# Second attention: row maxima of two heads at once on row halves, with the stacks and the maxima's rows laid out for it

## The edit

The maxima get stacks of their own, QM and KM: two parts each of queries and keys in place of three (4 products, 32 rows, and 32 bias rows: 64 rows), with two heads above one another, one on rows 0 to 63 and one on rows 64 to 127. `max_pair` issues the matmuls of two heads one behind the other on these row halves, into two ring banks, and signals once. KS and QS stay for the scores, now in two stacks in place of three. The queries' positions are stored with the blocks of the two halves alternating, so the two rows of maxima each go in one transfer in place of four. TensorE issues the four score matmuls of a unit together, then a pair, the products with the values, and the other pair. The maxima are transposed and split behind chunk 3 in place of chunk 1.

```diff
@@ -1372,7 +1372,13 @@
 BROWS = PARTS * 2 * BT
 MROW = KROWS + BROWS
 KALL = MROW + 2
-STACKS = 3
+STACKS = 2
+
+MPARTS = 2
+MPRODUCTS = MPARTS * MPARTS * DH1
+MROWS = MPRODUCTS + MPARTS * 2 * BT
+MSTACK_DMAS, MSTACK_FIRST = 2 + 4 * MPARTS * MPARTS, 2
+ROW_AT = 3
 
 STACK_DMAS, STACK_FIRST = 19, 2
 PRS = 4
@@ -1391,7 +1397,7 @@
     def turn(c):
         if c < CHUNKS1:
             order.append(("max", c))
-        if c % 32 == 1 and 32 < c < CHUNKS1 + 2:
+        if c % 32 == ROW_AT and 32 < c < CHUNKS1 + 4:
             order.append(("row", c // 32 - 1))
 
     for c in range(4 * LEAD):
@@ -1419,6 +1425,7 @@
         "msplit mrows scored exped multiplied taken oturned inverted normed yturned yt yt_last out biased added "
         "logits table").split())
     z.stacks = [sem(f"at1_stacks{t}") for t in range(STACKS)]
+    z.mstacks = [sem(f"at1_mstacks{t}") for t in range(STACKS)]
     with ExitStack() as tmp:
         def sb(name, shape, dt=F32):
             return tmp.enter_context(nc.sbuf_tensor("at1_" + name, shape, dt))
@@ -1429,6 +1436,7 @@
         V = sb("V", [P, NT, D])
         Y = sb("Y", [P, NT, D])
         KS, QS = sb("KS", [P, STACKS, 4, SEQ], BF16), sb("QS", [P, STACKS, 4, SEQ], BF16)
+        KM, QM = sb("KM", [P, STACKS, 2, SEQ], BF16), sb("QM", [P, STACKS, 2, SEQ], BF16)
         FAC = sb("FAC", [P, H1, P])
         WP, HB = sb("WP", [P, D]), sb("HB", [P, D])
         VG = sb("VG", [P, 2, BT, 4, 32])
@@ -1463,15 +1471,26 @@
         def chunk(c):
 
             hs, k = c // 32, c % 32
-            return hs // 2, hs // 2 % STACKS, (k // 2) % 4, 4 * (hs % 2) + k // 8, k % 2
+            return hs // 2, hs // 2 % STACKS, (k // 4) % 2, 4 * (hs % 2) + k // 8, (k // 2) % 2
+
+        def queries(ap):
+
+            return ap.rearrange("p (i a n) -> p a i n", a=2, n=P)
+
+        def wide(ap):
+
+            return ap.rearrange("p (a i n) -> p a i n", a=2, n=P)
+
+        def parts(n, k):
+
+            return queries(SPL[:, n, k, :]) if n % 2 == 0 else wide(SPL[:, n, k, :])
 
         def maxima_rows(eng, hs, k):
 
             t, half = hs // 2 % STACKS, hs % 2
             eng.wait_ge(z.msplit, hs + 1)
-            for h in range(4):
-                eng.dma_start(QS[MROW + k:MROW + k + 1, t, h, half * BANK:(half + 1) * BANK].rearrange("o (i n) -> o i n", n=P),
-                              MR[4 * h:4 * h + 4, k, :]).then_inc(z.mrows, 16)
+            into = QS[MROW + k:MROW + k + 1, t, :, :].rearrange("o h (i a n) -> o (h i) a n", a=2, n=P)[:, :, half, :]
+            eng.dma_start(into, MR[:, k, :]).then_inc(z.mrows, 16)
 
         def diagonals(gu):
 
@@ -1504,31 +1523,64 @@
                                 row = PROWS * r + DH1 * (k if side == 0 else (k - r) % PARTS)
                                 sp.dma_start(into[row:row + DH1, t, :, :], SPL[q::QUADS, n, k, :]).then_inc(z.stacks[t], 16)
 
+                def max_first_rows(t):
+                    for h in range(2):
+                        at = 64 * h + MPRODUCTS
+                        sp.dma_start(QM[at:at + MROWS - MPRODUCTS, t, :, :].rearrange("r p n -> r (p n)"), g.i["c_max_qrows"]
+                                     ).then_inc(z.mstacks[t], 16)
+
+                def max_bias_rows(s):
+                    for h in range(2):
+                        at = 64 * h + MPRODUCTS
+                        sp.dma_start(KM[at:at + MROWS - MPRODUCTS, s % STACKS, :, :].rearrange("r p n -> r (p n)"),
+                                     g.i["c_max_krows"][s // 2, h]).then_inc(z.mstacks[s % STACKS], 16)
+
+                def max_part_rows(s):
+
+                    q, b, t = s // 2, s % 2, s % STACKS
+                    for k, ready in enumerate((y.high, y.mid)):
+                        for side, into in enumerate((QM, KM)):
+                            n = 2 * b + side
+                            sp.wait_ge(ready, n + 1)
+                            for r in range(MPARTS):
+                                product = MPARTS * k + r if side == 0 else MPARTS * r + k
+                                for h in range(2):
+                                    row = 64 * h + DH1 * product
+                                    sp.dma_start(into[row:row + DH1, t, :, :], SPL[q + QUADS * h::2 * QUADS, n, k, :]
+                                                 ).then_inc(z.mstacks[t], 16)
+
                 sp.dma_start(W[:, :], g.i["c_Wqkv1"]).then_inc(y.loaded, 16)
                 sp.dma_start(bq[:, :], g.i["c_bqk"]).then_inc(y.loaded, 16)
                 sp.dma_start(bv[:, :], g.i["c_bv"].partition_broadcast(P)).then_inc(y.loaded, 16)
+                max_first_rows(0)
+                max_bias_rows(0)
                 first_rows(0)
                 bias_rows(0)
                 sp.dma_start(WP[:, :], g.i["c_Wproj"]).then_inc(y.out, 16)
                 sp.dma_start(HB[:, :], g.i["c_bproj"].partition_broadcast(P)).then_inc(y.out, 16)
+                max_part_rows(0)
                 part_rows(0)
-                sp.wait_ge(z.maxed, 1)
-                first_rows(1)
-                bias_rows(1)
-                part_rows(1)
+                max_first_rows(1)
+                max_bias_rows(1)
                 sp.dma_start(FAC[:, :, :], g.i["c_factor"]).then_inc(z.factors, 16)
-                first_rows(2)
-                bias_rows(2)
                 for hs in range(HALVES):
-                    s = hs // 2 + 2
+                    s = hs // 2 + 1
                     maxima_rows(sp, hs, 0)
                     if hs:
                         maxima_rows(sp, hs, 1)
-                    if hs == 0:
-                        part_rows(2)
-                    elif hs % 2 and hs >= 3 and s < STEPS1:
-
-                        sp.wait_ge(z.multiplied, UNITS * (s - 2))
+                    if s == STEPS1:
+                        continue
+                    if hs % 2 == 0:
+
+                        wait(sp, z.maxed, 32 * (s - 1))
+                        if s > 1:
+                            max_bias_rows(s)
+                        max_part_rows(s)
+                    else:
+
+                        wait(sp, z.scored, 2 * UNITS * (s - 1))
+                        if s == 1:
+                            first_rows(1)
                         bias_rows(s)
                         part_rows(s)
 
...
@@ -1619,13 +1671,13 @@
 
                 maxima_rows(act, 0, 1)
                 for gu in range(STEPS1 * UNITS):
+                    if gu % BT == 2 and gu > BT:
+                        take(gu // BT - 1)
                     for r in range(2):
                         act.wait_ge(z.scored, 2 * gu + r + 1)
                         wait(act, z.multiplied, gu - PRS + 1)
                         act.activation(PR[:, gu % PRS, 2 * r:2 * r + 2, :].rearrange("p h n -> p (h n)"),
                                        g.psum[:, 2 * r * BANK:(2 * r + 2) * BANK], ACT.Exp).then_inc(z.exped, 1)
-                        if r == 0 and gu % BT == 2 and gu > BT:
-                            take(gu // BT - 1)
                 for k in range(3):
                     norm_root(act, g, last_norm, k)
                 take(HALVES - 1)
...
@@ -1670,9 +1734,9 @@
                         low(n)
 
                 def reduce_chunk(c):
-                    dve.wait_ge(z.maxed, c + 1)
-                    r = c % 32
-                    dve.tensor_reduce(MX[:, 4 * (r // 2 % 4) + r // 8, r % 2:r % 2 + 1], bank(("max", c))[:, :], AX,
+                    dve.wait_ge(z.maxed, c // 2 + 1)
+                    _, _, pair, I, khalf = chunk(c)
+                    dve.tensor_reduce(MX[:, 4 * (2 * pair + c % 2) + I % 4, khalf:khalf + 1], bank(("max", c))[:, :], AX,
                                       ALU.max).then_inc(z.reduced, 1)
 
                 def maxima(hs):
@@ -1684,7 +1748,7 @@
 
                 def split_maxima(hs):
                     dve.wait_ge(z.mturned, hs + 1)
-                    wait(dve, z.mrows, 128 * hs)
+                    wait(dve, z.mrows, 32 * hs)
                     turned = bank(("row", hs))[0:16, 0:P]
                     dve.tensor_copy(MR[:, 0, :], turned).then_inc(z.mhigh, 1)
                     dve.wait_ge(z.mhigh, hs + 1)
...
@@ -1801,12 +1865,16 @@
                         kind, i = order[at[item] - RING]
                         pe.wait_ge({"max": z.reduced, "row": z.msplit, "out": z.normed}[kind], i + 1)
 
-                def max_chunk(c):
-
-                    s, t, h, I, khalf = chunk(c)
-                    ring_free(("max", c))
-                    pe.matmul(bank(("max", c))[:, :], QS[0:MROW, t, h, I * P:(I + 1) * P],
-                              KS[0:MROW, t, h, khalf * BANK:(khalf + 1) * BANK], start=True, stop=True).then_inc(z.maxed, 1)
+                def max_pair(c):
+
+                    s, t, pair, I, khalf = chunk(c)
+                    for h in range(2):
+                        ring_free(("max", c + h))
+                    for h in range(2):
+                        rows = slice(64 * h, 64 * h + MROWS)
```

(62 more changed lines are left out.)

## The computation

```python
x = x + 0.5 * _L0_ffn_ref(...)      # quantised linear map
x = x + _L0_attn_ref(...)           # 16 heads of 64, causal
x = x + 0.5 * _L0_ffn_ref(...)
x = x + 0.5 * _L1_ffn_ref(...)      # 16 experts, top-k
x = x + _L1_attn_ref(_layernorm(x), W_qkv, b_qkv, W_proj, b_proj)
x = x + 0.5 * _L1_ffn_ref(...)

def _L1_attn_ref(x, W_qkv, b_qkv, W_proj, b_proj):     # B, T, C = 2, 1024, 128; H, D = 16, 8
    q, k, v = split(x @ W_qkv + b_qkv)                 # [B, H, T, D] each
    alibi = minimum(idx[None, :] - idx[:, None], 0)
    scores = einsum('bhtd,bhsd->bhts', q, k) / sqrt(D) + slopes[:, None, None] * alibi
    w = softmax(scores, axis=-1)                       # over the 1024 keys s
    y = einsum('bhts,bhsd->bhtd', w, v)
    return y @ W_proj + b_proj
```

## Where the time went without the edit

| | |
|---|---|
| time, median of 3 runs | 1325.85 us |
| the profiled execution's own time, its span | 1338.45 us, 1336.7 us |
| granted TensorE clock, mean of the profiled execution | 0.925 |
| busy over the span: PE, DVE, ACT, POOL | 1179.0, 845.3, 705.9, 520.2 us |
| maxima matmuls (line 1808), 512 of 120 rows x 512 columns | 205.3 us busy |
| reductions to maxima (line 1675), 512 | 318.1 us busy |
| scores (line 1823), 512 of 122 rows x 512 columns | 191.8 us busy |
| products with the values (line 1839), 1024 records | 136.2 us busy |
| exponentials (line 1625), 256 | 251.5 us busy |

### Profiler output for the unedited kernel

One profiled execution on the slowest core, in us unless ns is written; L12 is line 12 of the kernel. 1 busy time (PEld: TensorE's weight loads), 2 busy tenths in 40 slices (PEclk: granted clock), 3 DMA queues, 4 the chain that ended last, 5 costly groups with the idle time before them and its releaser, 6 DMA issues. The chain is left out here.

```text
span 1336.7 us, 18924 instructions
## 1 busy us (share of the span) xinstructions
PE 1179.0 (88%) x6275; PEld 584.1 (44%) x6275; DVE 845.3 (63%) x1874; ACT 705.9 (53%) x883; POOL 520.2 (39%) x540
## 2 busy tenths in 40 slices
PE   4899999999999977679857999999999999777885
PEld 2444444444444953469722222223222223446774
DVE  6366666666656467623337988888888884584232
ACT  3678777777778153022223466666666667421221
POOL 0066566665657103268600111311321321035774
PEclk9899999999999978789967799999999999697898
DMA  2000100100101106147544402022022000313662
GB/s 81 1 6 24 33 22 22 32 22 22 38 17 33 34 1 193 21 110 189 98 101 93 94 1 48 2 48 49 1 49 48 1 2 1 117 46 70 147 179 22
DMA packets 59211, 70.75 MB, mean 53 GB/s; under 512 B 21354, under 2 KB 45806, under 8 KB 58478
## 3 DMA queue, kind: packets, MB, share of 16 engines
q1 hardware_dynamic: 44956, 60.76, 17.5%
q0 software_dynamic: 11264, 8.92, 4.7%
q10 hardware_dynamic: 2920, 0.16, 0.1%
HBM read 50.25 MB, written 9.83 MB: 45 GB/s over the span
## 5 line engine op out<-in xcount | busy, mean ns | idle before, releaser
L1675 DVE TENSOR_REDUCE at_MX<-psum 128x1 f32<-128x512 f32 x512 | 318.1, 682 | 54.0 <-PE psum L1808 54.0
L1625 ACT ACTIVATE at_PR<-psum 128x1024 f32<-128x1024 f32 x256 | 251.5, 1022 | 164.6 <-PE psum L1823 163.5
L1808 PE MATMUL psum<-at_KS,at_QS 120*128 120x512 bf16 x512 | 205.3, 403 | 7.7 <-DMA at_KS<-at_SPL 6.7
L1562 POOL TENSOR_TENSOR at_PR<-at_PR,at_FAC 128x512 f32<-128x512 f32 x64 | 81.0, 1266 | 329.6 <-ACT at_PR L1625 329.6
L1823 PE MATMUL psum<-at_QS,at_KS 122*128 122x512 bf16 x512 | 191.8, 385 | 0.8 <-DMA at_QS<-at_MR 0.3
L478 ACT ACTIVATE PR<-psum 128x1024 f32<-128x1024 f32 x144 | 141.0, 1027 | 82.1 <-PE psum L762 74.0
L483 ACT ACTIVATE PR<-PR 128x1024 f32<-128x1024 f32 x144 | 144.5, 1062 | 0.0
L762 PE MATMUL psum<-Q,K 64*128 64x512 f32 (+3 forms) x768 | 143.5, 502 | 1.2 <-ACT PR L478 1.2
L1839 PE MATMUL psum<-at_PR,at_VG 128*32 128x512 f32 x1024 | 136.2, 604 | 8.4 <-ACT at_OTS L1618 4.5
L774 PE MATMUL psum<-PR,V 128*64 128x512 f32 (+3 forms) x768 | 139.7, 495 | 0.1
L1330 PE MATMUL psum<-moe_XGT,moe_WE 128*128 128x256 f32 x512 | 125.6, 402 | 7.5 <-ACT moe_XGT L1089 7.5
(11 more groups left out here) (223 smaller groups left out, 1566.6 us busy)
## 6 DMA issues: line engine op xcount, KB each, us to landing
moe_WE<-in_c_We SPq DMA_DIRECT2D x32, 768.0 KB
XB<-at_r_dram SPq DMA_DIRECT2D x32, 256.0 KB, 3.9
at_QS<-at_SPL SPq DMA_DIRECT2D x72, 64.0 KB
at_KS<-at_SPL SPq DMA_DIRECT2D x72, 64.0 KB
at_KS<-in_c_krows SPq DMA_DIRECT2D x8, 384.0 KB
moe_rows_dram<-XNS SPq DMA_DIRECT2D x2, 1152.0 KB, 11.5
at_QS<-at_MR SPq DMA_DIRECT2D x124, 1.0 KB
Wqkv<-in_c_Wqkv SPq DMA_DIRECT2D x8, 192.0 KB
```

Source lines behind the costliest of these rows:

```text
L1562: pool.tensor_tensor(pr, pr, FAC[:, 4 * (s // 2):4 * (s // 2) + 4, :], ALU.mult).then_inc(z.factored, 1)
L1625: act.activation(PR[:, gu % PRS, 2 * r:2 * r + 2, :].rearrange("p h n -> p (h n)"), g.psum[:, 2 * r * BANK:(2 * r + 2) * BANK], ACT.Exp).t ...
L1675: dve.tensor_reduce(MX[:, 4 * (r // 2 % 4) + r // 8, r % 2:r % 2 + 1], bank(("max", c))[:, :], AX, ALU.max).then_inc(z.reduced, 1)
L1808: pe.matmul(bank(("max", c))[:, :], QS[0:MROW, t, h, I * P:(I + 1) * P], KS[0:MROW, t, h, khalf * BANK:(khalf + 1) * BANK], start=True, st ...
```

## Expected

TensorE and VectorE alternate as the limit, then VectorE alone: 22 us gained in the halves, 3 gained and 2 lost at the start, 23 in all, less 5 for unseen waits. Predicted 1308 us, 8 times in 10 between 1287 and 1325.

## Measured

Faster: a run takes 2.9% less time than it did.

The changed kernel takes 1286.73 us (median of 4, 1285.83 to 1290.31) against 1325.24 us before: a ratio of 0.9709, 95% interval 0.9689 to 0.9729, 38.5 us less. The profiled execution of before had taken 1338.45 us, 13 us above its median; it entered the attention at 690.15 us, where the one after did so at 676.7. That difference lies ahead of everything the change touches, so both traces are read from the start of the stage.

What follows compares the result with a forecast made beforehand.

Steps and rivals of the forecast that it cites:

- Row halves take two of four slots out of each unit: Maxima matmuls on TensorE: two of four 0.22 us slots leave each unit, taking TensorE's work from 2.85 to about 2.45 us.
- so the time falls by 22 us: Attention halves with maxima: each costs 1.5 us less, over 14.5 halves 22 us.
- VectorE becomes the limit, with 0.1 us idle a pair: Attention units: VectorE limits, idling about 0.1 us a pair, as 0.7 us of handshake exceeds the 0.62 us covering reduction.
- the price of a half: New half of the attention: 21.4 us of VectorE work + 16 x 0.1 + 0.5 for short operations' waits = 23.5 us.
- The 5 us taken off for unseen waits: Whole sum: the forecast gain of 23 us was cut by 5 us for waits that the author did not see.
- The last units, which have no maxima: End of the attention: the last 12 units, without maxima, were to gain nothing.
- a half was put at 25.0 us before the change: Attention before the change: 16 units of 3.12 us each, 25.0 us a half, of which VectorE works 21.4.
- The sum for the new half: New half of the attention: VectorE's work, pair idle time and short operations' waits add up to 23.5 us.
- The start gains 3 us and loses 2: Stage start: fewer parts let the first maxima start about 3 us sooner; 24 pairs ahead of the first scores lose 2.
- The forecast's way to a slower time: Pairs needing two free banks stall TensorE's fixed order: 1.5 us a pair, 26.0 us a half, 1339 us; chance of slower 0.11.

## Afterwards

### Why the prediction missed, and where the 38 us come from

**The direction was right, the size was not.** Forecast were 1308 us and a range of 1287 to 1325; measured were 1286.73 us. The gain is 38.5 us, more than double the 18 that were forecast.

**The main cause is time that TensorE lost in a few long units of each half, not the row halves.** The prediction gave nothing for it. Without row halves, with both matmuls of a pair on all 128 rows and a signal for each, the kernel takes 1296.0 us: about 29 of the 38 us are there without them. Steps from one kernel to the next, each a run:

| kernel | us | ratio to before | step |
|---|---|---|---|
| before | 1325.2 | 1 | |
| TensorE's new order alone | 1325.6 | 1.0006 | 0 |
| and the outputs copied ahead of the exponentials | 1313.4 | 0.9902 | -12 |
| and separate stacks for the maxima, 2 parts, 128-row matmuls | 1310.0 | 0.9874 | -3 |
| and two transfers in place of eight, the maxima turned 2 chunks later | 1296.0 | 0.9760 | -14 |
| and row halves, with a handshake by pairs (the change) | 1286.7 | 0.9709 | -9 |

Worked out from the ratios the steps are +1, -14, -4, -15 and -7 us, so a step is good to some 2 us; the ratio of the kernel of 1296.0 us has the widest interval, 0.9720 to 0.9800. The second table has the time from one unit's products to the next one's (means between 760 and 1070 us), and shows where the time went. (Over all 15 halves between the last reductions of the maxima, the first of which has in part no scores, a half is 24.79, 23.47 and 22.63 us.)

| unit | before | all rows, a signal each (1296.0 us) | the change |
|---|---|---|---|
| regular | 2.85 | 2.83 | 2.61 |
| the one whose products wait for the copy | 3.45 | 2.83 | 2.61 |
| outputs transposed | 3.64 | 3.27 | 3.29 |
| maxima turned | 3.31 or 3.90 | 3.15 | 3.46 |
| half (8 units) | 24.9 | 23.4 | 22.4 |

The copy: before the change, ScalarE copied the outputs of a half behind an exponential, while TensorE's next products needed that bank. The early copy is worth 12 us from the kernel of 1325.6 us; put back late it costs 14 us in the kernel of 1296.0 us (1309.7) and 18 us in the changed kernel (1304.9).

The transfers: their 14 us are not a wait that the kernel before had. There TensorE waited 0.3 us in all for the maxima's rows, and the unit in which a half's scores begin took the regular 2.85 us. The new order alone brought 4.7 us of such waiting in; that it still cost nothing must be a gain elsewhere, in part the unit with the transposes (3.27 us in place of 3.64). Two transfers and the later turn then take away what the order brought in (3.29 us to 2.83 where the scores begin) and 0.26 us of the unit that turns the maxima (3.41 to 3.15). The two were changed together in that step, so these are shares of the units and not of the time. With eight transfers the later place makes it worse: with row halves as well, that kernel took 1330.9 us.

**"Row halves take two of four slots out of each unit" was right, "so the time falls by 22 us" was not.** Both matmuls of a pair end within 0.39 us where two in a row need 0.60, and the maxima matmuls' busy time halves (205.3 us to 105.0). The Trainium skill, "TensorEngine Tiling (Array Packing)", Overview, has two row tiles at up to twice the speed; the trace agrees on the pair, whose two matmuls take the time of one. But the row halves take a half only from 23.47 us to 22.63, since VectorE's reductions become the limit. With the late copy, the eight transfers and the earlier turn put back in the changed kernel it took 1319.5 us, 5 less than before. The same page of the Trainium skill, Performance Considerations, says: "Tiling speeds up TensorE but not PSUM evacuation". That is this kernel: VectorE is busy 48.47 of 50 us.

**"VectorE becomes the limit, with 0.1 us idle a pair" was right in its first half.** The step that failed is the price of a half: 21.4 us of VectorE's work, 16 x 0.1 us idle behind the pairs and 0.5 us for the waits of the short operations, 23.5 us in all. Measured were 22.63 us, and VectorE stood still 1.53 of 50 us, 0.7 us a half in place of 2.1. The 0.1 us came from 0.7 us between a reduction's end and the next usable pair. It had 0.10 us from weight load to matmul (the row it was read from has 0.15) and 0.05 for the second matmul; both matmuls of a pair start with the load (894.29 and 894.30), so the way is about 0.12 + 0.01 + 0.39 + 0.04 = 0.56 us, an estimate, less than the reduction that covers it. Nineteen reductions run without a gap. They do run slower, 0.655 us each against 0.62, so a pair costs VectorE 0.07 us more than before after all, as busy time and not as a wait.

**Two smaller terms missed on the same side, one on the other.** The 5 us taken off for unseen waits had the wrong sign. The last units, which have no maxima, were to gain nothing; from the last half's maxima to the load of the next table behind the last exponentials the time fell from 40.6 to 37.6 us. On the other side, a half was put at 25.0 us before the change, where 24.79 were measured over the 15 halves. The forecast's gain of 18 us was 22 in the halves, 1 at the start and 5 off; measured were 32.4 in the halves, 1.9 at the start and 3.0 at the end.

**The sum for the new half left TensorE's waits out, and came near only because the change removes them.** It took a half as VectorE's work plus its own waits. In that kernel of 1319.5 us, at 24.45 us a half, TensorE's two waits of 0.83 us (transfers) and 0.85 us (copy) came out at VectorE as 0.90 and 0.95 us. TensorE has spare time in every unit, but the ring has three banks, so by the code it can run at most a pair and a half ahead, and spare time of earlier units is not there when a wait comes.

**"The start gains 3 us and loses 2" was nearly right.** From the first transfer of the stage to the end of the first 32 chunks it took 49.9 us before and 47.9 after; with all rows and a signal for each matmul 45.7. The granted clock is 0.50 there before the change (720 to 750 us; the page shows 9 tenths only from 769 us on, not from 735) and 0.53 after it (700 to 720 us). At that clock a pair of matmuls takes 0.61 us and the handshake by pairs shows, 0.20 us idle a pair.

**The forecast's way to a slower time (a pair costs 1.5 us, 1339 us) exists, and the row halves are what keeps it away here.** With both matmuls on all rows and the handshake by pairs kept, a pair cost 1.5 us and the kernel took 1341.9 us; with each matmul waiting for its own bank and signalling by itself, 1296.0 us. Pairing the handshake costs 46 us where the matmuls run one behind the other. What it costs on row halves was not measured.

### What to carry to other kernels

Before pricing a faster operation on the engine that limits, list the units that are longer than the regular one and what stands in each: here they were worth about three times the doubled matmuls. List them again after a change of order, as a new order can bring in a wait that the old one did not have. Slack of an engine counts only as far as the ring between it and its consumer reaches; a wait longer than that passes to the limiting engine. A signal for a group of operations is free only while the group takes less time than what the consumer still has to do.

### What the runs showed of the hardware that was not expected

- Two matmuls of 64 rows and 512 columns on the two row halves took 0.39 us together at the full clock, and two of 128 rows in a row 0.60 us.
- A wait of 2.12 us (the kernel with row halves, eight transfers and the later turn) was followed by a granted clock of 0.50, the level of 1.2 GHz, from 916 to 918 us: eight records of the products took 1.87 us in place of 1.07. In five of twelve halves the wait had such a slow unit behind it, with a granted clock of 0.50 to 0.60, and in the other seven it had none; what decides is not shown. The waits of 0.83 and 0.85 us in the kernel of 1319.5 us left the clock of their 50 us windows at 1.00. The Trainium skill, "TensorE: Matmul & The Clock Gate", HAM oscillation, describes waits for transfers after which TensorE runs at half its clock; the trace agrees in those five halves. A half of that kernel takes 25.35 us against 22.63 of the change.
- The same 512 reductions can take VectorE longer by the order in which TensorE feeds them: busy time rose from 318.1 us before to 327.4 with the new order alone, 326.3 with all rows and a signal for each matmul, and 329.5 in the changed kernel. Since it rises with single signals too, the signal for a pair is not the cause of most of it; the cause is open.
